# A graph attention layer: where the projection's row statistics stand among the engines' work

## The edit

The statistics of block 1 are taken right after the first two batches are normalised, ahead of the setup of constants and parameters. Inside the projection the statistics of a block stand ahead of `take_rows` instead of behind it, and ScalarE takes the deviations of block m beside transfer 2m - 4 instead of 2m - 5. The last step of the parameters has a semaphore of its own, for which TensorE's first projection waits.

```diff
@@ ScalarE, rectify_beside
-                if n == 0:
-                    deviations(2)
-                elif n % 2 == 1 and (n + 5) // 2 < BLOCKS:
-                    deviations((n + 5) // 2)
+                if n % 2 == 0 and (n + 4) // 2 < BLOCKS:
+                    deviations((n + 4) // 2)
@@ TensorE, project
                 pe.wait_ge(acts_t_ready, m + 1)
+                if m == 0:
+                    pe.wait_ge(params_ready, 1)
@@ VectorE, project_beside
                     take_top(n // CHUNKS, unit_of_step[n // CHUNKS])
-                take_rows(n)
                 if n % 2 == 0 and n // 2 + 3 < BLOCKS:
                     take_stats(n // 2 + 3)
+                take_rows(n)
@@ VectorE, setup
             take_stats(0)
             norm(0)
             norm(1)
+            take_stats(1)
             dve.wait_ge(ident_ready, 2)
...
-            setup.link(nc.vector.tensor_tensor(bias_ext[:, S1:S1 + 1], bias_ext[:, S1:S1 + 1], b2_col[:, :], ALU.add))
-
-            take_stats(1)
+            nc.vector.tensor_tensor(bias_ext[:, S1:S1 + 1], bias_ext[:, S1:S1 + 1], b2_col[:, :], ALU.add)\
+                .then_inc(params_ready, 1)
+            dve.wait_ge(params_ready, 1)
+
             take_stats(2)
             norm(2)
```

More of the change, by code:

```diff
@@ L255, in gat_kernel @@
         ident_ready = sem("ident_ready")
+        params_ready = sem("params_ready")
         pool_consts = sem("pool_consts")
```

## The program it belongs to

```python
def _layernorm(x, axis=-1, eps=1e-05):
    m = jnp.mean(x, axis=axis, keepdims=True)
    v = jnp.var(x, axis=axis, keepdims=True)
    return (x - m) / jnp.sqrt(v + eps)

# x (8192, 256) float32, adj (8192, 8192) int32, about 5 ones in a row
h = jnp.maximum(_layernorm(x, axis=-1), 0.0)
h = h @ W1 + b1
e = jax.nn.leaky_relu((h @ a1)[:, None] + (h @ a2)[None, :] + b2, 0.2)
attention = jnp.where(adj > 0, e, jnp.float32(-1000000000000.0))
attention = jax.nn.softmax(attention, axis=1)
x = x + jax.nn.elu(attention @ h)
```

## The kernel as it stood

| | |
|---|---|
| median of 3 runs | 938.62 us (938.55 to 942.16) |
| profiled execution | 938.7 us, span 936.9 us |
| TensorE matmul busy | 683.1 us (73%) |
| VectorE busy | 511.3 us (55%) |
| ScalarE busy | 601.0 us (64%) |
| GpSimd busy | 547.8 us (58%) |
| DMA | 337.11 MB in packets, mean 360 GB/s |
| chain that ended last | DMA 46%, PE 14%, ACT 11%, issue 10%, DVE 9%, POOL 8% |

### Profiler output for the unedited kernel

The page is one execution under the profiler, slowest core; times in us unless marked ns, Lnnn a source line. Parts: engine busy times, 40 slices in busy tenths (PEclk is TensorE's granted clock), DMA queues, the critical chain, the costliest instruction groups (busy, mean ns, idle before and its releaser), DMA issues.

```text
span 936.9 us, 10284 instructions
## 1 busy us (share of the span) xinstructions
PE 683.1 (73%) x2654; PEld 404.3 (43%) x2654; DVE 511.3 (55%) x2272; ACT 601.0 (64%) x498; POOL 547.8 (58%) x557
## 2 busy tenths in 40 slices
PE   1688778667777777687777787769686876867674
PEld 0456555134543444244443544235353543534363
DVE  8676676531474346524473247463654556576652
ACT  0566566776677677767776677667676776667411
POOL 2111111277737772777447771777777777777772
PEclk9999999779888797777996799698897898889877
DMA  8899999999999999999999999999999999999421
GB/s 297 309 351 358 356 366 359 389 390 391 389 400 395 390 392 400 397 390 392 395 395 392 390 379 403 394 391 379 392 392 391 388 384 391 383 380 390 149 73 48
DMA packets 115338, 337.11 MB, mean 360 GB/s; under 512 B 16438, under 2 KB 37498, under 8 KB 115280
## 3 DMA queue, kind: packets, MB, share of 16 engines
q1 hardware_dynamic: 78928, 277.50, 78.4%
q0 software_dynamic: 27136, 50.57, 15.3%
q10 hardware_dynamic: 9216, 8.39, 2.6%
HBM read 344.85 MB, written 16.81 MB: 386 GB/s over the span
## 4 chain that ended last, share of the span: by engine, by line
DMA 46%; PE 14%; ACT 11%; issue 10%; DVE 9%; POOL 8%; ACTq 0%; SPq 0%; POOLq 0%; DVEq 0%
DMA adj_sb<-adj 45%; ACT signs L475 10%; POOL gathered L458 8%; PE ps L628 8%; PE ps L588 4%; DMA gathered<-table,index 2%; DVE winners L764 1%; PE ps L565 1%; DVE stats L676 1%; DVE remaining L774 1%; DVE exp_out L863 1%; DVE gathered L704 1%; ACT exp_out L511 0%; DVE shortlists L771 0%; ACTq L516 0%
## 5 line engine op out<-in xcount | busy, mean ns | idle before, releaser
L458 POOL DMA_INDIRECT gathered<-table,index x512 | 516.9, 1010 | 232.3 <-issue 151.2
L475 ACT ACTIVATE signs<-adj_sb,below 128x2048 bf16<-128x2048 int32 x256 | 509.8, 2000 | 191.9 <-DMA adj_sb<-adj 188.9
L588 PE MATMUL ps<-signs,scaled 128*128 128x512 bf16 (+2 forms) x1024 | 289.2, 423 | 176.0 <-ACT signs L475 175.5
L628 PE MATMUL ps<-gathered,weights 128*128 128x258 f32 x1024 | 286.2, 442 | 21.2 <-DVE weights L846 13.9
L628 PEld LDWEIGHTS ps<-gathered,weights 128*128 128x128 f32 x1024 | 229.2, 227 | 87.4 <-DVE weights L846 32.2
L588 PEld LDWEIGHTS ps<-signs,scaled 128*128 128x128 bf16 (+2 forms) x1024 | 93.1, 106 | 333.4 <-ACT signs L475 240.7
L764 DVE MAX8 winners<-ps 128x8 f32<-128x128 f32 x512 | 107.5, 281 | 180.8 <-PE ps L588 180.6
L446 POOL DMA_DIRECT2D table<-gathered x32 | 23.5, 735 | 117.1 <-DVE s_cols L708 117.1
L827 DVE TENSOR_TENSOR logits<-s_spread,gathered 128x64 f32<-128x64 f32 x64 | 14.2, 222 | 140.7 <-DMA gathered<-table,index 140.3
L565 PE MATMUL ps<-w_ext,gathered 128*128 128x258 f32 x256 | 64.2, 394 | 1.3 <-DVE s_cols L708 1.0
L510 ACT ACTIVATE relu_out<-ps,recip 128x256 f32<-128x256 f32 x64 | 29.8, 465 | 44.9 <-DVE recip L856 44.9
(11 more groups left out here) (96 smaller groups left out, 387.4 us busy)
## 6 DMA issues: line engine op xcount, KB each, us to landing
adj_sb<-adj SPq DMA_DIRECT2D x256, 1024.0 KB, 14.2
table<-gathered POOLq DMA_DIRECT2D x32, 257.0 KB, 8.0
x_sb<-x SPq DMA_DIRECT2D x16, 512.0 KB, 13.1
gathered<-table,index POOLq DMA_INDIRECT x512, 5.7
out<-result ACTq DMA_DIRECT2D x64, 128.0 KB, 6.4
w_ext<-L_gnn_W SPq DMA_DIRECT2D x1, 256.0 KB, 3.9
bound<-L_gnn_a SPq DMA_DIRECT2D x2, 128.0 KB, 6.5
w_ext<-L_gnn_b SPq DMA_DIRECT2D x1, 128.0 KB, 4.5
```

What stands on the lines that cost most here:

```text
L458: pool.indirect_dma_start(out=gathered[:, t % RING, q, 0:ROW], out_offset=None, in_=table, in_offset=bass.IndirectOffsetOnAxis(ap=index[:, ...
L475: nc.scalar.activation(signs[:, n % SIGN_RING, :, :], adj_sb[:, n % ADJ_RING, :, :], ACT.Sign, bias=below[:, :]).then_inc(signs_done, 1)
L588: last = nc.tensor.matmul(sums[k % 2][rows, cols], scaled[:, at, 0:u.groups], signs[:, n % SIGN_RING, t, cols], start=False, stop=(at == u ...
L628: last = nc.tensor.matmul(out_ps[q], weights[:, q, i, :], gathered[:, t % RING, i, :], start=(i == 0), stop=(i == PAIRS - 1))
```

## Expected

The prediction took the DMA as the limit over the whole span; 2.3 us (20 to 40 us), 1.8 (40 to 60) and about 1 from before 20 us made near 5 us, giving 933.6 us, range 929.5 to 938.5.

## On the chip

Change in run time: -0.40%.

The changed kernel takes 934.86 us (median of 22 runs, 930.23 to 938.59) against 938.49 us for the kernel before beside it (22 runs): ratio 0.9960, 95% interval 0.9945 to 0.9974. That is 3.6 us, with an interval of 2.4 to 5.2 us. The profiled execution took 933.94 us.

The account below looks back on a forecast made before the run.

Parts of the forecast that it names:

- That the DMA, and not the engines' work, is the limit: Over the whole span of projecting rows: signs idle 188.9 of 191.9 us on the DMA, engines' work stays the same.
- The beginning: Before the projection: block 1's statistics moved early, first signs near 18 us, first rows near 29 instead of 33.91, 4.8 us sooner.
- That the moved statistics cost nothing: In VectorE's setup: about 1.8 us of statistics and aggregation fit its gap of 2.36 us before 13.70.
- That little of the loop can be cashed: In the projection loop: ScalarE's 1.62 us wait drops out, but TensorE is busy 17.52 of 20 us and DMA shows no idle.
- The sum: DMA time at 362 GB/s: 2.3 us from 20 to 40, 1.8 from 40 to 60, about 1 earlier; near 5 us.
- The 1 us from before 20 us: Before 20 us of the kernel: about 1 us of gain, added to 2.3 and 1.8 us.
- That the DMA limit carries the gain to the end: Behind the early stage: the DMA limit keeps the gain of near 5 us to the end.
- The way to the other side: In the loop: statistics delay rows up to 1.8 us on 13 transfers, about 1 us each; about 945 us; slower 0.1.

## Afterwards

### Why the prediction was right, and where its steps were off

The prediction was 933.6 us, 4.9 us faster, with a range of 929.5 to 938.5; measured were 934.86 us and 3.6 us (2.4 to 5.2). That is 0.4%, so it became the smaller gain, within 0.5%, to which it gave a chance of 0.4, rather than one of over 0.5%, to which it gave 0.5.

**The main cause.** The kernel is bound by its DMA from 150 us on: 390 GB/s are moved, and ScalarE, which turns each adjacency tile to signs, waits for its tiles. So what counts is how many bytes have been moved by then. Before, the DMA ran short at 28.5 to 30 us (171 GB/s) and nearly dry at 37.5 to 40.5 us (22 and 63 GB/s), because SyncE issues a tile only when the signs have freed one of the five buffers. The change brings the first signs from 26.50 to 18.87 us and closes both holes: 15.12 instead of 12.97 MB between 20 and 60 us. That this is what pays was shown with a sixth tile in the ring of the kernel before, every engine's order kept: ScalarE still waits 1.62 us for statistics on every second transfer, the holes vanish, and the kernel takes 934.97 where the kernel before takes 938.26 us (2.7 us, interval 0.9 to 4.5). So neither a faster engine nor a shorter cycle was needed for the gain. With the sixth tile and the change together it is 934.87 us, no less.

**That the DMA, and not the engines' work, is the limit** held. In the profiled execution the signs were 9.4 us ahead at transfer 8, but 4.4 us at transfer 32: from 50 us on ScalarE waits for tiles (38.0 us between 40 and 160 us, before 8.9). An engine's lead beyond what the DMA can deliver was not kept.

**The beginning**, block 1's statistics ahead of the constants, was read rightly as the larger part: first signs expected near 18 us, measured 18.87; alone it gave 3.2 us (932.58 against 936.00). **That the moved statistics cost nothing**, as VectorE has a gap there, was not quite so: the gap of 2.36 us was there, but the block of x was not. In the four profiled executions with this beginning VectorE waited 0.8 to 2.0 us for it. In the changed kernel's execution the constants began 1.4 us late, of which 0.6 us are the identity matrix's, which GpSimd made later in that execution without waiting for anything that was moved, and the last step of the parameters began at 24.62 instead of 23.78 us. The first rows came 4.2 us sooner, not 4.8.

**That little of the loop can be cashed**, because the DMA shows no idle share from 40 us on and TensorE is busy 17.52 of 20 us, came out for another reason than the one given. The DMA's busy share of 1.01 for 40 to 60 us stood beside only 329 GB/s, with slices of 1.5 us at 216 to 284 in it, and the loop's cycle acts from 28 us on, on the hole at 37.5 to 40.5 us just ahead of that window. With only the loop's order changed, TensorE was busy 19.45 us in the same window, and the kernel gained 1.9 us (934.24 against 936.00, interval 0.3 to 3.5): the third signs, and the eighth tile behind them, come earlier. It is little only beside the other half (3.2 us for the beginning alone, 3.6 us for both), as both fill the same holes.

**The sum**, 2.3 us for 20 to 40 us, 1.8 for 40 to 60 and about 1 from before 20 us, came near by luck, as two of its terms were off in opposite directions. Between 20 and 40 us the rate went to 391 GB/s, above the 362 that was assumed: (391 - 320) x 20 us are 1.4 MB, 3.9 us at 362 GB/s, not 2.3. From 40 to 60 us it was 0.7 MB, 2.0 us. The 1 us from before 20 us, for which the prediction showed no row, didn't come: 5.44 MB by then against 5.58. So the lead was 2.01 MB at 60 us, 5.2 us at 390 GB/s, and 3.6 us of it (2.4 to 5.2) came out.

**That the DMA limit carries the gain to the end** held in the main: the lead is 3.5 us at transfer 100 and 4.2 at transfer 255. On the way the profiled execution lost part of its lead in bytes between 150 and 260 us (42.07 against 42.50 MB, 1.1 us at 390 GB/s); five of the six other kernels that were profiled show 387 to 391 GB/s at 150 to 200 us where it shows 378, so whether that belongs to the change is open.

**The way to the other side**, statistics delaying the rows and TensorE's next projection, showed up as 2.6 us of TensorE's projections waiting for the rows to be read in the whole execution (1.0 before), little beside ScalarE's 38.0 us of waiting for tiles. Its price was also added up wrongly: 13 transfers at 1 us are 13 us, so 951.6 us with nothing gained, not 945.

The Trainium skill, DMA: Bandwidth & Descriptors, section Specifications, puts the HBM limit of one core at about 358 GB/s, half of what a stack gives, and the fabric's ceiling at 435. The 360 GB/s of the projection would look like that limit; but the same execution of this one core moved 390 GB/s over 710 us (150 to 860), so 358 was no limit here, and the measurement decides. Why the projection stays near 360 is not shown.

### What to carry to other kernels

Where a later stage is bound by transfers, look in the early stages for holes in the DMA, in slices fine enough to see them: bytes per slice, not the busy share of a long window. Here three ways of having work queued there gained 3.2 us (an earlier first consumer), 1.9 us (a shorter cycle) and 2.7 us (one more buffer), with overlapping intervals, and they did not add up: one of them was enough. An engine's lead was worth only the bytes that it let the DMA move.

### What was not expected of the hardware

The setup's casts on VectorE took a time that depended on what GpSimd did beside them. VectorE's timeline of the kernel before:

```profile
15.68 2.08 DVE L904 CAST column<-column_high 1x1024 bf16<-1x1024 int16 x1
17.77 2.01 DVE L905 CAST column<-column_low 1x1024 bf16<-1x1024 int16 x1
```

GpSimd's, beside it:

```profile
15.59 1.89 POOL L441 MEMSET gathered<- 128x2080 f32 x1
17.43 2.08 POOL L442 MEMSET weights<- 128x2048 f32 x1
```

In the changed kernel, GpSimd's last memset, which ends at 19.71 us:

```profile
17.92 1.79 POOL L443 MEMSET weights<- 128x2048 f32 x1
```

And VectorE's casts beside it:

```profile
15.67 4.18 DVE L904 CAST scaled<-column_of 128x16 bf16<-128x16 f32 x8
19.78 0.41 DVE L906 CAST column<-column_high 1x1024 bf16<-1x1024 int16 x1
20.21 0.42 DVE L907 CAST column<-column_low 1x1024 bf16<-1x1024 int16 x1
```

The same cast takes 2.0 us beside a memset and 0.41 us behind it; each of the slow ones ends 0.1 to 0.3 us after a memset ends. The eight small casts ahead took 1.37 us before and 4.18 us after. Which casts meet the memsets hangs on about 1 us between the two engines: with the change and a ring of six tiles the small casts took 1.38 us and the other two 2.08 and 2.01 again. The group as a whole hardly changed (5.4 us before, 5.0 after). The Trainium skill, GPSIMD Engine Reference, section Key points, says that GpSimd shares its SBUF interfaces with VectorE and that instructions of VectorE in a two-port mode contend there; the trace agrees so far as each cast that met a memset ended only behind it. In which mode the casts ran no row here shows.
